# Neighbour quantiles on eight cores: products, scatter pieces and the order of the sorting networks rearranged

## The edit

Class 0 is sorted after a shorter stretch of MAX8 work, and GpSimd sums it before it gathers rows of x. Later stretches of MAX8 work, those after the networks of classes 0 to 4, become longer. In class 1's network the one-hots of class 2 are made from the fourth stage on; those of class 4 come before class 3's network. On TensorE and ScalarE the coefficients of classes 0 and 1 and of the MAX8 columns are moved, and those of classes 1 and 2 and the last of the MAX8 columns alternate with the sorting of rows. The hidden layer's start and sum of class 1 come ahead of the last gather. Block 1 becomes an output piece of its own, ahead of blocks 2 and 3. GpSimd's product of bias and mask becomes eight tensor_scalar operations. What ScalarE makes of the one-hots (`BY_ACT`) is as before.

```diff
--- before.py
+++ after.py
@@ -58,7 +58,7 @@
 WARM_UPS = 7
 WARM_AGAIN = 3
 BY_SYNC, BY_SCALAR = (0, 1, 3, 5), (2, 4, 6, 7)
-TOP_UNTIL = (11000, 20000, 20000, 23000, 25000, 27000, 33000)
+TOP_UNTIL = (11000, 14500, 22000, 26000, 29000, 32000, 33500, 35000)
 SLOTS_BETWEEN = 2
 MOST_SLOTS = 152
 TABLE = 120
@@ -194,7 +194,8 @@
 TOP = -1
 CHUNKS = [(TOP, g, 0) for g in TOP_ORDER] + [(c.index, a, b) for c in KLASS for a, b in c.chunks]
 TOP_COEFS = ((11, 26), (26, 48), (0, 4), (4, 11))
-COEFS = [(TOP, a, b) for a, b in TOP_COEFS] + [(c.index, a, b) for c in KLASS for a, b in c.coef_chunks]
+COEFS = ([(TOP, a, b) for a, b in TOP_COEFS[:2]] + [(c.index, a, b) for c in KLASS[:3] for a, b in c.coef_chunks]
+         + [(TOP, a, b) for a, b in TOP_COEFS[2:]] + [(c.index, a, b) for c in KLASS[3:] for a, b in c.coef_chunks])
 LAST_CHUNK = {k: i for i, (k, _, _) in enumerate(CHUNKS)}
 LAST_COEF = {k: i for i, (k, _, _) in enumerate(COEFS)}
 TOP_CHUNK = {g: i for i, g in enumerate(TOP_ORDER)}
@@ -278,7 +279,7 @@
     _used.append((_i, _at, _end, _flat))
 assert sorted(HOMES) == list(range(len(CHUNKS)))
 
-PIECES = [(1, 2, 3), (0,)]
+PIECES = [(1,), (2, 3), (0,)]
 PIECE_OF = [(n, i) for n, bs in enumerate(PIECES) for i in range(2 * len(bs))]
 LAST_BLOCKS = [4 * h + b for b in PIECES[-1] for h in range(2)]
 MLP_BLOCKS = [(h, b) for bs in PIECES for b in bs for h in range(2)]
@@ -307,10 +308,13 @@
 
 
 ITEMS = [("own", 0), *rows(1, 0, 2), ("counts", 0), *gathers(TOP), *rows(1, 2), *coefficients(TOP)[:2], *gathers(0), ("counts", 1),
-         *hots(1), *gathers(1), *rows(2), ("nodes", 0), ("counts", 2), *coefficients(TOP)[2:], *coefficients(0), *coefficients(1), *hots(2),
-         *rows(3), *gathers(2), ("counts", 3), *hots(3), *rows(4), *coefficients(2), *gathers(3), ("counts", 4), *hots(4),
-         *coefficients(3), *gathers(4), *coefficients(4), ("first", 0), ("sum", 1), ("sum", 2), ("sum", 3), ("itself", 0), ("sum", 4),
-         ("output", 0), ("output", 1)]
+         *hots(1), *gathers(1), *coefficients(0), *rows(2), ("nodes", 0), ("counts", 2),
+         *mixed(rows(3), coefficients(1) + hots(2)), *gathers(2), ("counts", 3), *mixed(rows(4), coefficients(2) + coefficients(TOP)[2:]),
+         *hots(3), *gathers(3), ("counts", 4), *hots(4),
+         *coefficients(3)[:1], ("first", 0), *coefficients(3)[1:], ("sum", 1), *gathers(4), ("itself", 0), *coefficients(4), ("sum", 2), ("output", 0),
+         ("sum", 3), ("sum", 4), ("output", 1), ("output", 2)]
+COEF_ITEMS = [i for kind, i in ITEMS if kind == "coefs"]
+assert COEF_ITEMS == list(range(len(COEFS)))
 ACT_CHUNKS = [i for kind, i in ITEMS if kind == "hot"]
 assert ACT_CHUNKS == sorted(ACT_CHUNKS) and set(ACT_CHUNKS) == set(BY_ACT)
 NODES_AFTER = sum(kind == "counts" for kind, _ in ITEMS[:ITEMS.index(("nodes", 0))])
@@ -426,8 +430,7 @@
 
         hidden_ps = [pair[2][:, h * BANK:(h + 1) * BANK] for h in range(2)]
 
-        y_banks = [bank[0][:, :], bank[1][:, :]]
-        y_ps = lambda i: y_banks[PIECE_OF[i][0]][:, PIECE_OF[i][1] * C:(PIECE_OF[i][1] + 1) * C]
+        y_ps = lambda i: bank[(PIECE_OF[i][0] + 1) % 2][:, i * C:(i + 1) * C]
 
 
         adj_loaded = [sem(f"adj_loaded{t}") for t in range(TILES)]
@@ -588,6 +591,8 @@
             pool.wait_ge(general_passed, 1)
             counts_hot(0)
             counts_hot(1)
+            pool.wait_ge(class_sorted, 1)
+            sum_class(0)
 
             pool.wait_ge(nodes_known, 2)
             for b in LAST_BLOCKS:
@@ -596,16 +601,18 @@
 
             counts_hot(2)
             pool.wait_ge(weights_loaded, 16 * 5)
-            steps.link(pool.tensor_tensor(rest[:, :, :], bc(bias2[:, :].unsqueeze(1), wide), bc(mask_at[:, :].unsqueeze(2), wide), ALU.mult))
+            for b in range(TILES):
+                steps.did(pool.tensor_scalar(rest[:, b, :], bias2[:, :], mask_at[:, b:b + 1], None, ALU.mult))
+            steps.wait()
             pool.wait_ge(x_gathered, 16 * len(LAST_BLOCKS))
             for b in LAST_BLOCKS:
                 pool.tensor_tensor(rest[:, b, :], rest[:, b, :], x_at[:, b, :], ALU.add).then_inc(rest_made, 1)
 
-            for n, ready in enumerate((1, 2, 3, 4, 5)):
-                pool.wait_ge(class_sorted, ready)
+            for n in range(1, len(KLASS)):
+                pool.wait_ge(class_sorted, n + 1)
                 sum_class(n)
-                if n + 3 < len(RANGES):
-                    counts_hot(n + 3)
+                if n + 2 < len(RANGES):
+                    counts_hot(n + 2)
             pool.wait_ge(out_filled, 16)
             for i, (h, b) in enumerate(MLP_BLOCKS):
                 at = h * 4 + b
@@ -879,30 +886,27 @@
                     chunk_next[0] = next(making, len(CHUNKS))
                     slots -= 1
 
-            def sort(k, last, finds=0):
+            def sort(k, last, finds=0, first_made=0):
 
                 c = KLASS[k]
                 dve.wait_ge(gather_copied, LAST_CHUNK[k] + 1)
                 if c.own_first:
                     dve.wait_ge(own_placed, len(GROUPS) + 1)
-                for pairs in c.stages:
+                for n, pairs in enumerate(c.stages):
                     for op, apart_by, by, a, b, to, piece in pairs:
                         step.did(dve.tensor_tensor(slots_of(side(k, to), c.cols, piece, by), slots_of(side(k, a), c.cols, piece),
                                                    slots_of(side(k, b), c.cols, piece, apart_by), op))
                     made = step.n
-                    if chunk_next[0] <= last:
+                    if chunk_next[0] <= last and n >= first_made:
                         make_one_hots(last, SLOTS_BETWEEN)
                     elif pairs is not c.stages[-1]:
                         top8_items(finds)
                     dve.wait_ge(dve_step, made)
                 dve.engine_nop().then_inc(class_sorted, 1)
 
-            def finish_earlier():
-
-                done = 0
-                for blocks in PIECES[:-1]:
-                    finish(done, 2 * len(blocks))
-                    done += 2 * len(blocks)
+            def finish_piece(n):
+
+                finish(sum(2 * len(blocks) for blocks in PIECES[:n]), 2 * len(PIECES[n]))
 
             found_at, arrived, top_next = {}, set(), [0]
 
@@ -1004,24 +1008,25 @@
             top8(TOP_UNTIL[1])
             sort(0, 0, 1)
             top8(TOP_UNTIL[2])
-            sort(1, LAST_CHUNK[2], 1)
+            sort(1, LAST_CHUNK[2], 1, 3)
             make_one_hots(LAST_CHUNK[2], MOST_SLOTS)
             top8(TOP_UNTIL[3])
             sort(2, LAST_CHUNK[3], 1)
-            make_one_hots(LAST_CHUNK[3], MOST_SLOTS)
+            make_one_hots(LAST_CHUNK[4], MOST_SLOTS)
             top8(TOP_UNTIL[4])
-            sort(3, LAST_CHUNK[4], 1)
-            make_one_hots(LAST_CHUNK[4], MOST_SLOTS)
+            sort(3, 0, 1)
             top8(TOP_UNTIL[5])
             sort(4, 0, 1)
             top8(TOP_UNTIL[6])
-            finish_earlier()
+            finish_piece(0)
+            top8(TOP_UNTIL[7])
+            finish_piece(1)
             top8(TOP_PLAN[-1][0])
             weigh(EVEN_COLUMNS[:6])
             weigh(EVEN_COLUMNS[6:])
             step.wait()
             dve.engine_nop().then_inc(summed, 1)
-            finish(len(MLP_BLOCKS) - 2 * len(PIECES[-1]), 2 * len(PIECES[-1]))
+            finish_piece(2)
 
         @block.tensor
         def _(pe):
@@ -1328,7 +1333,7 @@
                     for s in range(c.weighed):
                         summed_slot = to_hidden(side(i, c.most)[:, s * c.cols:(s + 1) * c.cols], c.first, c.end)
                 elif kind == "output":
-                    if i:
+                    if i == len(PIECES) - 1:
                         pe.wait_ge(classes_summed, 1)
                         pe.wait_ge(summed, 1)
                         summed_slot = to_hidden(agg, 0, BY_AGG)
```

## What the kernel has to compute

```python
def ref(x, adj, mask, W1, b1, W2, b2):          # (8,1024,64), (8,1024,1024)
    adj_ = where(eye, 1.0, adj); neigh = (adj_ > 0) & ~eye
    rank = cumsum(neigh) - neigh; nb = neigh.sum(-1)
    skip = where(nb > 10, (nb + 1) // 2, 1)      # drop every skip-th neighbour, both ways
    rem = neigh & (skip > 1) & (rank % skip == skip - 1) & mask
    nd = where(rem | rem.T, 0, adj_) > 0
    s = sort(where(nd[..., None], x[:, None], inf), axis=2)   # per node, per channel
    agg = sum(w * interpolated(s, tau * (nd.sum(2) - 1)) for tau, w in
              zip((.25, .5, .75), (.25, .5, .25)))
    return (relu((x + agg) @ W1 + b1) @ W2 + b2) * mask
h = maximum(layernorm(x), 0)
out = x + ref(h, adj, nodemask, ...)
```

## Baseline

| what | value |
| --- | --- |
| time, median of 3 | 173.28 us (172.81 to 174.13) |
| profiled execution, its own time | 175.13 us |
| its span, slowest core | 173.4 us (cores 168.8 to 173.4) |
| busy | TensorE 131.2, VectorE 149.2, ScalarE 84.0, GpSimd 58.5 us |
| VectorE busy from 90 to 105, 105 to 120 | 14.96 and 15.00 us of 15.00 |
| TensorE clock granted 90 to 105, 105 to 120, 120 to 135 | 1.00, 0.66, 1.00 of full |
| GpSimd, products and sums of class 0 | 109.93 to 115.37 us |
| GpSimd, products of class 2 | 142.72 to 144.90 us |
| VectorE, MAX8 plan from 11000 to 20000 | 85.65 to 94.79 us |
| GpSimd, six adding stores issued | 157.64 to 168.38 us |

### Profiler output for the unedited kernel

How to read it: one execution, slowest core, us unless ns; L and a number is a source line. 1 busy time by engine, 2 the same in 40 slices (tenths; PEclk the granted TensorE clock), 3 DMA queues, 4 the chain that set the end, 5 groups by cost and what they waited for, 6 DMA issues and landing times.

```text
span 173.4 us, 4402 instructions; the slowest of 8 cores (168.8 to 173.4 us)
## 1 busy us (share of the span) xinstructions
PE 131.2 (76%) x1570; PEld 97.5 (56%) x1570; DVE 149.2 (86%) x731; ACT 84.0 (48%) x188; POOL 58.5 (34%) x132
## 2 busy tenths in 40 slices
PE   3859997469937999959999993799968859970120
PEld 1336764246635656749766983479657848960120
DVE  5758999795899996999999999999769979999710
ACT  2946799966541434850422953668179353030010
POOL 8395100001910090000200029950049044505883
PEclk9999999957995799996999997559999999996555
DMA  5996330000000000000000000000000000001231
GB/s 184 239 345 201 87 71 0 2 4 0 2 6 4 0 4 2 0 4 0 4 2 4 0 4 17 0 0 4 0 0 6 4 2 4 0 4 9 16 16 22
DMA packets 3849, 5.50 MB, mean 32 GB/s; under 512 B 2592, under 2 KB 2720, under 8 KB 3808
## 3 DMA queue, kind: packets, MB, share of 16 engines
q1 hardware_dynamic: 2240, 2.75, 5.6%
q10 hardware_dynamic: 592, 2.10, 4.0%
q0 software_dynamic: 992, 0.33, 2.3%
HBM read 4.92 MB, written 0.52 MB: 31 GB/s over the span
## 4 chain that ended last, share of the span: by engine, by line
PE 40%; DVE 35%; DMA 8%; ACT 7%; issue 5%; POOL 2%; ACTq 1%; DVEq 1%
PE pair L1214 17%; PE pair L1123 11%; DMA adj_in<-in_adj 8%; DVE found L929 6%; DVE early L931 6%; DVE early L890 4%; DVE perm L740 3%; PE pair L1237 3%; DVE early L713 2%; PE pair L1139 2%; DVE perm L707 2%; DVE perm L708 2%; ACT filled L1420 2%; PE pair L1204 2%; ACT coef L1473 1%
## 5 line engine op out<-in xcount | busy, mean ns | idle before, releaser
L890 DVE TENSOR_TENSOR early<-early 128x116 f32<-128x116 f32 (+14 forms) x130 | 39.0, 359 | 3.6 <-ACT early L1437 3.5
L1123 PE MATMUL pair<-perm,key 128*128 128x304 f16 (+3 forms) x256 | 31.2, 287 | 1.4 <-ACT key_t L1414 1.4
L1123 PEld LDWEIGHTS pair<-perm,key 128*128 128x128 f16 x256 | 25.0, 106 | 7.2 <-issue 2.5
L584 POOL TENSOR_SCALAR count_hot<-count,counted 128x96 f16<-128x96 f16 (+4 forms) x6 | 10.6, 1775 | 52.3 <-ACT count L1459 52.3
L1214 PE MATMUL pair<-adj_in,feat_hi 128*64 128x240 f16 (+7 forms) x144 | 21.7, 316 | 0.0
L1214 PE MATMUL pair<-adj_in,feat_lo 128*64 128x240 f16 (+7 forms) x144 | 21.6, 315 | 0.0
L929 DVE MAX8 found<-early 128x8 f32<-128x139 f32 (+22 forms) x155 | 18.8, 192 | 1.6 <-ACT early L1428 1.5
L931 DVE MATCH_REPLACE8 early<-found,early 128x89 f32<-128x89 f32 (+23 forms) x107 | 19.9, 196 | 0.0
L1420 ACT ACTIVATE filled<-key_t 128x304 f16<-128x304 f16 (+3 forms) x32 | 12.7, 396 | 3.0 <-PE pair L1139 1.8
L560 POOL TENSOR_TENSOR early<-early,coef 128x72 f32<-128x72 f32 (+11 forms) x17 | 12.2, 747 | 4.4 <-DVEq L898 4.4
L1414 ACT ACTIVATE key_t<-pair 128x304 f16<-128x304 f32 (+3 forms) x32 | 11.6, 363 | 4.2 <-PE pair L1123 3.5
(11 more groups left out here) (163 smaller groups left out, 282.1 us busy)
## 6 DMA issues: line engine op xcount, KB each, us to landing
adj_in<-in_adj SPq DMA_DIRECT2D x4, 512.0 KB, 8.6
adj_in<-in_adj ACTq DMA_DIRECT2D x4, 512.0 KB, 12.7
x_in<-in_x SPq DMA_DIRECT2D x1, 256.0 KB, 2.9
out<-in_x SPq DMA_DIRECT2D x1, 256.0 KB, 4.8
out<-centred,node_at POOLq DMA_INDIRECT x8
w<-in_L_gnn_W SPq DMA_DIRECT2D x3, 32.0 KB, 2.4
bias<-in_L_gnn_b SPq DMA_DIRECT2D x1, 32.0 KB, 4.2
x_in<-in_x,node_at POOLq DMA_INDIRECT x2
```

Of the source, the lines that this page charges most:

```text
L584: made = pool.tensor_scalar(count_hot[:, i, :, a:b], count[:, :, a:b], counted[:, i:i + 1], None, ALU.is_equal)
L890: step.did(dve.tensor_tensor(slots_of(side(k, to), c.cols, piece, by), slots_of(side(k, a), c.cols, piece), slots_of(side(k, b), c.cols, p ...
L1123: last = pe.matmul(sorted_ps[n % 2][:, 0:2 * (b - a)].rearrange("p (h j) -> p h j", h=2), key[:, t, m * P:(m + 1) * P], perm[:, t, :].rear ...
```

## Forecast, written ahead of the run

VectorE was taken to bound the kernel where the change acts (busy 29.96 of 30 us from 90 to 120). Terms 3.5 + 3.5 + 1.8 - 2.8 = 6.0 us took 173.28 to 167.3 us, 8 in 10 between 163.8 and 171.8.

## Timing with the edit

Faster: a run takes 3.6% less time than it did.

| | before | after |
| --- | --- | --- |
| time, median of 4 | 173.48 us (172.81 to 174.13) | 167.26 us (166.60 to 167.65) |
| ratio | | 0.964, 95% interval 0.959 to 0.969 |
| profiled execution, its own time | 175.13 us | 167.26 us |
| its span, slowest core | 173.4 us | 165.5 us |
| VectorE busy | 149.2 us | 143.3 us |

The change takes 6.2 us off the median. The two profiled executions lie 7.9 us apart in span, since the one of before was 1.7 us above its median; what follows accounts for the span of those two. Experiments are compared by their ratio to the kernel before, run on the same chip, because that kernel's median differed from chip to chip (173.5, 174.3 and 175.0 us).

A forecast was written before the change was run, and what follows sets the result against it.

The forecast's parts named there:

- Waits for gathers: VectorE's waits for gathers of class 2 (2.41 us) and class 3 (1.14 us) go by alternating coefficients with rows: up to 3.5 us.
- Products slow the networks: GpSimd's products cost networks of classes 0, 1 and 2 4.8 us; placed beside MAX8, an estimated 3.5 us return.
- two equal stages: In class 2's network on VectorE: 1.16 us alone, 1.95 us (the longer stage) beside products that lasted 4.39 us.
- GpSimd's lag behind block 0: Block 0, finished at 166.87, waited until 168.65 behind six GpSimd stores; two of them earlier free 1.8 us.
- New waits: VectorE asks sooner for class 4's gather and two finished pieces, so waits ahead of the finishes cost 2.8 us.
- The rival: Products slow nothing, gathers of classes 2-4 and finished pieces come late: 5 us waits, 175.2 us; slower by over 1%: 0.07.
- the first half: Of the rival: products slowed nothing; class 2's longer stage was long because of its access pattern.

## Looking back

### Why the prediction was right, and where its steps were not

**Main cause.** The kernel went from 173.5 to 167.3 us because the stretch that VectorE sets became 8.1 us shorter in the profiled executions: its sorting networks fell from 39.0 to 34.6 us and its idle time from 3.9 to 1.3 us. With GpSimd's products (and class 0's additions) removed, the networks fell by 3.8 us in the kernel before and by 0.1 us in the changed one, so most of the networks' gain, 3.7 of 4.4 us, is the new place of that work beside MAX8. With the stretches of MAX8 work put back to their old ends, the networks were at 39.0 us again and the kernel took 0.975 of the time before in place of 0.964. The idle time that went is two waits for gathers, and the new order of coefficients and rows on TensorE and ScalarE, alone in the kernel before, removed both and took it to 0.982. No part carries the gain by itself: taken out of the changed kernel alone, the new stretches cost 2.0 us, the new order of coefficients 2.0 us, and the early output piece 3.5 us.

**The time, right.** The prediction was 167.3 us, and 167.26 us were measured. It was a sum of four terms; two of them missed by about as much in opposite directions, and some of the gain was in no term. The right size is sound work in two terms and luck in the rest.

**Waits for gathers, 3.5 us: right in size, incomplete in cause.** Both waits (2.41 and 1.14 us) are gone. The prediction put that down to coefficients alternating with rows, which ends TensorE's time at the lower clock (0.66 granted between 105 and 120, now 1.00). That alone removes them: with nothing but the new order on TensorE and ScalarE the kernel took 0.982 of the time before, with no gather wait, though 0.66 was then granted between 135 and 145. But so does the rest of the change without it, with its longer MAX8 stretches ahead of the networks: with the coefficients in their old order in the changed kernel there was no gather wait either. That order has another use, to have class 0's coefficients ready: without it its products began at 106.4 in place of 98.5, beside a network, and the kernel took 0.975.

**Products slow the networks, 3.5 us back: right in mechanism, somewhat low.** The prediction read the effect from two equal stages, 1.16 us alone and 1.95 us beside the products. With the products cut the longer one took 1.15 us, and in the changed kernel it takes 1.15 us. It sized the cost at 40% of the products' 12.0 us, 4.8 us; it was 3.8 us, or 32% (about 2 us of the 12.0 are class 0's additions). It expected 3.5 of it back and 3.7 came (3.8 - 0.1). The remaining 0.7 us of the networks' 4.4 us stands in the first operations of class 1's network: 2.51 us before, beside GpSimd's product of bias and mask and also with the other products cut, and 1.67 us now. The prediction had not counted that, nor one-hots, which fell from 8.7 to 7.6 us. VectorE's one-hots lose beside the products as well: the second pair in class 2's network took 1.81 us, and 1.22 us with the products cut. The Trainium skill, "SBUF — State Buffer", section "SBUF: two separate sides", says that a VectorE instruction with two SBUF inputs and a GpSimd instruction that reads SBUF take one shared pair of ports by an exclusive lock. By that rule the two operations of the longer stage had to wait for a GpSimd product (4.39 / 5 = 0.88 us each); the trace agrees, with 0.79 us more, and MAX8, with one input, kept its pace: 36 of them took 3.28 us beside class 0's products and sums and 3.27 us without.

**GpSimd's lag behind block 0, 1.8 us: wrong.** The step that failed is that finishing block 1 early would free GpSimd for block 0. Its first plain store starts 1.8 us after block 0 is finished in both kernels. Six adding stores take 11 us, their row started 8.3 us earlier (157.64 to 149.32), and the finish of block 0 moved by nearly as much, 7.9 us (166.87 to 159.01). The early piece is not idle for that: without it the same lag was 4.0 us on the slowest core, and the kernel took 0.984 of the time before, 3.5 us more than with it. It keeps the row of stores from falling behind (without it the loss was larger than with either of the other two parts taken out), and it removes no lag.

**New waits, 2.8 us lost: mis-sized.** They are 0.9 us ahead of blocks 2 and 3 and 0.2 us ahead of a one-hot. TensorE's order was early enough by then that block 1 was finished with no wait. With blocks 1 to 3 as one piece, and their output behind all class sums, the wait was 3.8 us.

**The sum.** The predicted terms were 3.5 + 3.5 + 1.8 - 2.8 = 6.0. In the profiled pair they are 3.5 for the gathers, 4.4 for the networks, about 1.3 for one-hots and the rest of VectorE's work, 0.0 for the lag and -1.1 for new waits, together 8.1. The medians differ by 6.2 us, as the profiled execution of before was itself 1.7 us above its median. The terms therefore hold for the profiled pair, and their sum is not to be set against the medians to the tenth.

**The rival.** The way to end slower was that the longer stage came from its access pattern and that gathers came later. With the products cut from the kernel before, the stage was 1.15 us, and that rules out the first half; the gathers were early in every variant of the changed kernel. Its stated end, 175.2 us, is also 0.4 us above what its waits give (173.28 + 5 - 3.5 = 174.8).

### What to carry to other kernels

Where VectorE bounds a stretch, look at equal operations of one group in the timeline and at what GpSimd does beside them. Here two-input GpSimd work cost VectorE's two-input work about a third of what the GpSimd work itself lasted, over the whole kernel, and MAX8 nothing, so the remedy was to place it beside MAX8, not to cut either. The third is no constant: five products that lasted 7.93 us left one pair of network operations at 1.15 us and took four others from 1.24 to 1.89 us. Before counting such time as won, check that what feeds the engine comes earlier too: with the products cut but TensorE's order old, 3.8 us less work gave 2.0 us. A serial row of stores at the end moves with whatever starts it: the early first piece made no gain of its own, but without it 3.5 us of the gain were lost.

### What the runs showed of the hardware that was not expected

- GpSimd can lose more than VectorE does. The five products of class 1 took 2.84 us beside MAX8 work, 4.39 us beside class 2's network and its one-hots before, and 7.93 us beside the same kind of work in the changed kernel with the old coefficient order.
- A single-input GpSimd operation suffers as well. One `count_hot` operation (128x240) took 1.91 us before and 5.87 us in the changed kernel, both times beside class 2's network and one-hots, and 0.90 us beside MAX8 work in the changed kernel without products; why the first two differ so much no run shows. The 5.87 us cost no time: GpSimd then waited 2.84 us for VectorE, and TensorE did not wait for the result. The Trainium skill, "GPSIMD Engine Reference", section "1. Specifications", names VectorE instructions in a two-port mode beside those with two SBUF inputs as the ones that contend; which of the two held this operation is not told apart by any run here.
- Bias times mask took 1.49 us as one two-input operation and lengthened the two network operations beside it from 1.67 to 2.51 us. As eight tensor_scalar operations it took 6.32 us (108.48 to 114.80), beside network operations of 1.36, 0.91 and 1.71 us, which took 1.32, 0.83 and 1.59 us with GpSimd idle. So the slower form cost VectorE's networks 0.24 us in place of 0.84.
